# Half of a normalisation moved into the last step of an attention loop, and the last layer's loads brought forward

## The chip, the cores and the metric

The kernel runs on one core of a Trainium2 chip. Its time is the device time of one execution in microseconds (us). The engines are TensorE (PE; its weight loads are PEld), VectorE (DVE), ScalarE (ACT), GpSimd (POOL) and SyncE (SP), which issues the DMAs here. Each engine works through its own program in order, and semaphores tie the programs together.

## What is computed

Two transformer layers over x of shape (2, 1024, 256), all in float32. In each the input is normalised once, and an attention and a feed-forward part are added to it. Cut to what matters:

```python
xn = layernorm(x)
x = x + L0_attn(xn) + L0_ffn(xn)     # 16 heads, signed softmax, causal; table-coded weights
xn = layernorm(x)                    # "the second normalisation"
x = x + L1_attn(xn) + L1_ffn(xn)

def L1_attn(X):                      # it normalises once more, with gamma and beta
    Xn = layernorm(X) * gamma + beta
    Q, K, V = split(Xn @ W_in + b_in)
    K, V = rotary(K), rotary(V)
    A = 0.5 * sum_over_rows(K / norm(K) * V / norm(V)) + 0.5     # one row per batch
    return (A[:, None, :] * Q) @ W_out + b_out + X

def L1_ffn(x):                       # three-valued weights: -m, 0, +m, with m = mean |w|
    h = square(relu(x @ ternary(w_fc).T))
    return h @ ternary(w_proj).T
```

Each tensor multiplied in TensorE is split into an upper part and a lower part (names with hi and lo), and a product is three matmuls, hi*hi, lo*hi and hi*lo (`split_products`, lines 77 to 79).

## The kernel before, in words

Three blocks follow each other, each with a barrier of all engines at its end: `front_block` (first normalisation, first layer's feed-forward part), `heads_block` (first layer's attention) and `back_block` (the whole second layer). The running sum lies in `acc`, 16 tiles of 128 rows by 256: tiles 0 to 7 are batch 0, 8 to 15 batch 1. `xt_hi` and `xt_lo` hold the transposed normalised input.

**heads_block.** One unit is one head of one batch, 32 units in all. The program of each engine is written as a list of steps per slot, where a step names a unit by its distance d (-1: the unit before, 0: this one, 1: the next) and is left out when that unit does not exist. There are 34 slots, from `Unit(0, -1)` to `Unit(H, 0)`; in the last of them only the steps with d = -1 are left, so it drains unit (15, 1). The output of unit (15, 0), the last addition to batch 0, is added in the slot before. VectorE's steps in the last slot are `negate(-1, 7)`, `weights_lo(-1, 6)`, `z_lower(-1, 0)`, `weights_lo(-1, 8)`, `weights_lo(-1, 10)`, `reciprocals(-1)`, `z_lower(-1, 1)` and the four `add_out(-1, q)`. TensorE's are the last transpositions, the two `value_product`s and four `output(-1, q)`; each takes one of four PSUM banks in turn (`take_bank`), and so waits for the reader of what stood there: `output(-1, 3)` waits for `add_out(-1, 2)`, `output(-1, 1)` for `z_lower(-1, 1)`. The scores use two further PSUM tensors of two banks each. SyncE loads each head's weights and values from its own list of slots.

**back_block.** Four groups g of four tiles. VectorE's order is written by hand:

- `statistics(g)` (lines 1586 to 1599): variances; ScalarE's `roots(g)` (1432, 1433) follows, then VectorE's `normalise(g)` (1604, 1607) into `xn`.
- TensorE's `transposes(g)` (1814), ScalarE's `upper(g)` (1439), VectorE's `lower(g)` (1615) fill `xt_hi` and `xt_lo`.
- ScalarE's `scaled_weights` (1446 to 1453) wait for all small arrays; TensorE's `setup` (1822 to 1832) gives bias rows and the transposed query weights; VectorE's `bias_rows` adds them.
- `keys_values(g)`: per tile six matmuls on TensorE and one eviction on VectorE (1630), through three banks in turn, so that the product of tile t waits for the eviction of tile t - 3.
- `ternary_weights` (1637 to 1652): thresholds, then for each of two weight arrays m a comparison over 1280 columns (1649) and a combination (1652).
- Per batch: ScalarE's squares (1478), GpSimd's `cross_products` (1542 to 1547), VectorE's `products`, `differences`, `inverse_norms` (1661 to 1681), TensorE's `column_gate` (48 matmuls of one column, 1864), then `column_mix`, `gated_weights` and `gate_product`.
- The feed-forward part: `hidden(n)` for 20 pieces (TensorE 1901, 1902, ScalarE 1494 and 1505, VectorE 1715, 1720, GpSimd 1554), and eight `outputs(n)` (1925, 1926) with the additions (1735, 1741) and the stores.
- GpSimd adds `xn` to `acc` (1568) once all four groups are normalised.

The loads of the last layer (lines 1412 to 1421) are issued at the start of back_block.

## Time and profile before

| | |
|---|---|
| median of three timed runs | 1255.0 us (1254.68 to 1255.99) |
| the profiled execution's own time | 1251.14 us |
| its span, first to last instruction | 1249.4 us |
| granted TensorE clock, mean | 0.965 |
| busy: PE, DVE, ACT, POOL | 1173.8, 975.6, 959.2, 932.1 us |
| heads_block ends, back_block starts | 1108.5, 1108.8 us |

How to read it: a busy share over the whole span says little here, since the blocks have different limits. The heads fill most of the span at a period of 25.9 us a unit; the change lies in the last 165 us. There one reads what each engine was waiting for (in square brackets at the end of a line of the timeline: how long it idled before, and who released it), and the granted clock, where 1.00 is 2.4 GHz and 0.50 is 1.2 GHz.

### The profile page before, as it was taken

The page shows a single profiled execution, that of the slowest core. Times are in us where ns is not written, and L with a number is a line of the kernel's source. Part 1 is how long each engine was busy: PE and PEld are TensorE (multiplying, and loading weights), DVE is VectorE, ACT ScalarE, POOL GpSimd, SP SyncE. Part 2 cuts the span into 40 slices and gives each one's busy share as a digit, 9 for nine tenths or more (in the row PEclk, how much of TensorE's full clock was granted, in tenths as well). Part 3 has the DMA queues.
Part 4 walks back from the last instruction along what each step waited for, and adds up shares of the span by engine and source line. Part 5 has one row for each costly group of instructions (what it writes and reads, how often), then busy time and mean ns, then how long its engine had stood idle before and what let it go on. Part 6 is the DMA issues. An engine that isn't in the chain of part 4 may idle for free. (4 is left out here: it accounts for less than half of the span.)

```text
span 1249.4 us, 21007 instructions
## 1 busy us (share of the span) xinstructions
PE 1173.8 (94%) x6434; PEld 981.8 (79%) x6434; DVE 975.6 (78%) x2082; ACT 959.2 (77%) x2036; POOL 932.1 (75%) x941
## 2 busy tenths in 40 slices
PE   6999899769999999999999999999999999857998
PEld 4778788648888888888888888888888888635788
DVE  6777322258999999999989999999999999558665
ACT  3788523158999999999999999999999999935432
POOL 1544422378999999999999999999999999617211
PEclk9999999879999999999999999999999999978879
DMA  6444200101101011010110101101011001030001
GB/s 226 152 174 158 94 1 1 29 1 51 31 22 35 18 51 31 22 35 18 51 30 23 35 18 52 30 23 35 18 51 31 22 23 35 1 106 0 2 17 51
DMA packets 56205, 56.36 MB, mean 45 GB/s; under 512 B 2976, under 2 KB 44320, under 8 KB 56096
## 3 DMA queue, kind: packets, MB, share of 16 engines
q1 hardware_dynamic: 55280, 54.42, 13.7%
q8 instruction: 54, 0.88, 0.3%
q10 hardware_dynamic: 816, 0.60, 0.2%
q14 instruction: 55, 0.45, 0.1%
HBM read 36.14 MB, written 18.87 MB: 44 GB/s over the span
## 5 line engine op out<-in xcount | busy, mean ns | idle before, releaser
L983 POOL TENSOR_TENSOR a_g<-a_g,a_e 128x128 f32<-128x128 f32 (+7 forms) x256 | 362.2, 1432 | 5.4 <-ACT a_e L856 2.7
L1043 DVE CUSTOM_DVE_ANT_0 a_e<-a_scores,a_g 128x128 f32<-128x128 f32 (+7 forms) x256 | 189.8, 756 | 27.5 <-issue 13.4
L1072 DVE SCALAR_TENSOR_TENSOR a_rot_b<-a_bank,a_bias,a_sin 64x512 f32<-64x512 f32 x256 | 192.0, 750 | 3.7
L856 ACT ACTIVATE a_e<-a_e,a_nmax 128x128 f32<-128x128 f32 (+7 forms) x256 | 192.3, 778 | 0.0
L865 ACT ACTIVATE a_e<-a_g 128x128 f32<-128x128 f32 (+7 forms) x256 | 176.1, 688 | 13.0 <-POOL a_g L983 12.9
L1008 POOL TENSOR_TENSOR a_qk_lo<-a_rot_a,a_qk_hi 128x512 fp32r<-128x512 f32 x128 | 179.1, 1405 | 0.1
L1194 PE MATMUL a_bank<-ident,a_g 128*128 128x128 f32 x1152 | 169.6, 274 | 10.0 <-POOL a_g L983 4.0
L847 ACT ACTIVATE a_g<-a_scores 128x128 f32<-128x128 f32 (+7 forms) x256 | 162.7, 651 | 17.7 <-PE a_scores L79 13.9
L998 POOL TENSOR_TENSOR a_rot_a<-a_rot_a,a_rot_b 128x512 f32<-128x512 f32 x128 | 165.3, 1291 | 11.8 <-DVE a_rot_b L1072 11.7
L1194 PEld LDWEIGHTS a_bank<-ident,a_g 128*128 128x128 f32 x1152 | 136.1, 141 | 23.9 <-POOL a_g L983 8.6
L77 PE MATMUL a_scores<-a_qk_hi 128*128 128x512 f32 (+3 forms) x384 | 144.4, 376 | 6.3 <-DVE a_top L1043 4.2
L79 PE MATMUL a_scores<-a_qk_hi,a_qk_lo 128*128 128x512 f32 (+3 forms) x384 | 132.8, 346 | 0.0
L78 PE MATMUL a_scores<-a_qk_lo,a_qk_hi 128*128 128x512 f32 (+3 forms) x384 | 132.5, 345 | 0.0
L1126 DVE SCALAR_TENSOR_TENSOR acc<-a_bank,a_rec,acc 128x256 f32<-128x256 f32 x256 | 106.5, 478 | 28.4 <-PE a_bank L1237 28.4
L77 PE MATMUL a_bank<-xt_hi,a_w_hi 128*128 128x512 f32 x256 | 108.5, 424 | 7.8 <-DVE a_rot_b L1072 4.2
L1069 DVE SCALAR_TENSOR_TENSOR a_rot_a<-a_bank,a_bias,a_cos 128x512 f32<-128x512 f32 x128 | 95.3, 745 | 14.0 <-PE a_bank L79 10.0
L1086 DVE TENSOR_TENSOR a_wt_lo<-a_bank,a_wt_hi 128x512 fp32r<-128x512 f32 x128 | 87.8, 686 | 21.7 <-ACT a_wt_hi L900 21.6
L79 PE MATMUL a_bank<-xt_hi,a_w_lo 128*128 128x512 f32 x256 | 102.9, 402 | 0.0
L78 PE MATMUL a_bank<-xt_lo,a_w_hi 128*128 128x512 f32 x256 | 102.7, 401 | 0.0
L975 POOL TENSOR_SCALAR_AFFINE_SELECT a_g<-a_g 128x128 f32<-128x128 f32 x256 | 75.1, 297 | 36.4 <-ACT a_g L847 35.1
L877 ACT ACTIVATE a_qk_hi<-a_rot_a 128x512 fp32r<-128x512 f32 x128 | 79.4, 634 | 19.5 <-POOL a_rot_a L998 18.5
L77 PEld LDWEIGHTS a_scores<-a_qk_hi 128*128 128x128 f32 x384 | 73.5, 191 | 13.7 <-POOL a_qk_lo L1008 6.4
(232 smaller groups left out, 3067.7 us busy)
## 6 DMA issues: line engine op xcount, KB each, us to landing
v_scr<-f_v_out SPq DMA_DIRECT2D x64, 256.0 KB, 2.4
a_v<-v_scr SPq DMA_DIRECT2D x32, 512.0 KB, 4.1
a_raw<-in_w_qkv SPq DMA_DIRECT2D x16, 385.5 KB, 3.3
acc<-in_x SPq DMA_DIRECT2D x4, 512.0 KB, 7.3
a_raw_o<-in_w_o SPq DMA_DIRECT2D x16, 128.0 KB, 2.0
out<-acc SPq DMA_DIRECT2D x8, 256.0 KB, 2.2
f_raw_v<-in_w_qkv SPq DMA_DIRECT2D x3, 518.0 KB, 4.6
f_idx<-in_idx SPq DMA_DIRECT2D x2, 688.0 KB, 10.3
```

The costliest lines, as they stand in the source:

```text
L77: pe.matmul(out, whi, xhi, start=(i == 0), stop=False, **flags)
L78: pe.matmul(out, whi, xlo, start=False, stop=False, **flags)
L79: last = pe.matmul(out, wlo, xhi, start=False, stop=(i == n - 1), **flags)
L847: act.activation(g[:, j % 4, 0:(j + 1) * P], scores[j % 2][:, score_columns(j)], ACT.Sign).then_inc(sign_done, 1)
L856: act.activation(r, r, ACT.Exp, bias=nmax[:, w.batch, t:t + 1], scale=1.0).then_inc(exp_done, 1)
L865: act.activation(e[:, t % 4, 0:(t + 1) * P], g[:, t % 4, 0:(t + 1) * P], ACT.Abs, accum_out=den[:, w.batch, t:t + 1]).then_inc(sum_done, 1)
L983: pool.tensor_tensor(a, a, e[:, t % 4, 0:(t + 1) * P], ALU.mult).then_inc(mult_done, 1)
L998: pool.tensor_tensor(rot_a[:, m % 2, :], rot_a[:, m % 2, :], rot_b[:, m % 2, :], ALU.add).then_inc(rotsum_done, 1)
L1008: pool.tensor_tensor(qk_lo[:, w.batch, mat, r], rot_a[:, m % 2, :], qk_hi[:, w.batch, mat, r].bitcast(F32), ALU.subtract).then_inc(qklo_do ...
L1043: dve.tensor_tensor_reduce(e[:, j % 4, 0:(j + 1) * P], scores[j % 2][:, score_columns(j)], g[:, j % 4, 0:(j + 1) * P], SCALE, 0.0, ALU.mul ...
L1072: last = dve.scalar_tensor_tensor(out=rot_b[b:b + 64, m % 2, :], in0=ps[a:a + 64, :], scalar=bias[a:a + 64, mat:mat + 1], in1=sin[a:a + 64 ...
L1194: last = pe.transpose(bank[:, (k - a) * P:(k - a + 1) * P], g[:, t % 4, k * P:(k + 1) * P], ident[:, :])
```

## The change

1. `SecondNorm` gathers the second normalisation (statistics, roots, normalise, residual, transposes, upper, lower), with its tensors and semaphores made outside both blocks. Groups 0 and 1 (batch 0) are put into the last slot of the heads, into each engine's list; their transposes go through the four banks of the scores. Groups 2 and 3 stay in the last block.
2. `load_last_layer`: six loads (scaled weights' source, gamma and beta, biases, output weights) are issued by SyncE behind the slot `Unit(0, 1)` of the heads. The two feed-forward weights and the tables stay at the start of the last block.
3. Several tensors of the last block are laid over tensors of the heads or over ones that are no longer read; `xn` is two halves, the first over `qk_hi` of batch 0.
4. The orders in the last block are rewritten: evictions one tile at a time between other steps; the three-valued weights in four pieces, `negative(0)`, `ternary_weights(0)`, `negative(1)`, `ternary_weights(1)`, the latter two between the two column gates; `hidden(0)` of TensorE ahead of the first column gate; ScalarE's sums ahead of its upper parts; GpSimd's residual sums (groups 2, 3) behind its trigonometric products.

The methods of `SecondNorm` are those of before with the group's banks handed in. The core of the diff:

```diff
+    def normal(self, g):
+        return self.xn[g // 2][:, g % 2 * self.TG:(g % 2 + 1) * self.TG, :]
+    def residual(self, pool, g):
+        t = self.acc[:, self.rows(g), :]
+        pool.wait_ge(self.norm, g + 1)
+        pool.tensor_tensor(t, t, self.normal(g), ALU.add).then_inc(self.res_done, 1)
...
+        norm_banks = [s[:, a:a + CH] for s in scores for a in (0, CH)]
+        def drains(u):
+            return isinstance(u.h, int) and u.h == H
...  SyncE
             slot(Unit(0, 1))
+            load_last_layer(sp)
...  ScalarE, last slot
                 exp(0, 3); total(0, 1); weights_qk_hi(1); total(0, 2)
+                if drains(u):
+                    norm2.roots(act, 0)
+                    norm2.roots(act, 1)
...
                 exp(1, 0); sign(1, 3); weights_t(0, 10)
+                if drains(u):
+                    norm2.upper(act, 0, norm_banks)
+                    norm2.upper(act, 1, norm_banks)
...  GpSimd, end of the last slot
+                if drains(u):
+                    norm2.residual(pool, 0)
+                    norm2.residual(pool, 1)
...  VectorE, last slot
+                magnitudes(0, 0); negate(-1, 7); weights_lo(-1, 6)
+                if drains(u):
+                    dve.wait_ge(acc_done, 4 * (2 * H - 1))
+                    norm2.statistics(dve, 0)
+                rotate(1, 0); z_lower(-1, 0); negate(0, 0); weights_lo(-1, 8)
+                if drains(u):
+                    norm2.statistics(dve, 1)
...
                 rotate(1, 2); reciprocals(-1); magnitudes(0, 4); negate(0, 4); rotate(1, 3)
+                if drains(u):
+                    dve.wait_ge(scores_done, 8 * (2 * H - 1))
+                    norm2.normalise(dve, 0)
+                    norm2.normalise(dve, 1)
                 magnitudes(0, 5); z_lower(-1, 1); negate(0, 5); add_out(-1, 0); add_out(-1, 1)
+                if drains(u):
+                    norm2.lower(dve, 0, norm_banks)
                 add_out(-1, 2); magnitudes(0, 6); weights_lo(0, 4); negate(0, 6); add_out(-1, 3)
                 magnitudes(0, 7)
+                if drains(u):
+                    norm2.lower(dve, 1, norm_banks)
...  TensorE, last slot
+                transposes(0, 2); output(-1, 0); output(-1, 1)
+                if drains(u):
+                    pe.wait_ge(max_done, 8 * 2 * H)
+                    norm2.transposes(pe, 0, norm_banks)
+                output(-1, 2); transposes(0, 3); transposes(0, 4); score(0, 7); transposes(0, 5)
+                if drains(u):
+                    norm2.transposes(pe, 1, norm_banks)
+                output(-1, 3); score(1, 0); transposes(0, 6)
...  last block, ScalarE
-            roots(0)
             scaled_weights()
-            roots(1)
-            upper(0)
-            roots(2)
+            norm2.roots(act, 2)
+            norm2.roots(act, 3)
             query_weights()
-            upper(1)
-            roots(3)
-            upper(2)
             absolute_sums()
-            upper(3)
+            norm2.upper(act, 2, bank)
+            norm2.upper(act, 3, bank)
...  last block, GpSimd
-            pool.wait_ge(norm, G)
-            for g in range(G):
-                t = acc[:, chunk(g), :]
-                pool.tensor_tensor(t, t, xn[:, chunk(g), :], ALU.add).then_inc(res_done, 1)
...
             pool.tensor_tensor(cos2[:, :, :], cos2[:, :, :], xa[:, :, :], ALU.subtract).then_inc(trig, 1)
+            norm2.residual(pool, 2)
+            norm2.residual(pool, 3)
...  last block, VectorE (the order before: statistics(0) to differences(1), with ternary_weights
...  in one piece between keys_values(1) and keys_values(2))
+            norm2.statistics(dve, 2)
+            norm2.statistics(dve, 3)
+            norm2.normalise(dve, 2)
             bias_rows()
+            key_value(0)
+            norm2.normalise(dve, 3)
+            key_value(1)
+            key_value(2)
+            norm2.lower(dve, 2, bank)
+            key_value(3)
+            norm2.lower(dve, 3, bank)
+            key_value(4)
+            thresholds()
+            key_value(5)
+            negative(0)
+            key_value(6)
+            key_value(7)
+            ternary_weights(0)
+            for t in range(8, 12):
+                key_value(t)
             products(0)
+            key_value(12)
+            key_value(13)
             differences(0)
             inverse_norms(0)
+            key_value(14)
+            key_value(15)
+            hidden(0)
             column_sums(0)
             gated_weights(0)
-            hidden(0)
+            negative(1)
             hidden(1)
             products(1)
             hidden(2)
             hidden_lower(1)
+            ternary_weights(1)
+            hidden(3)
             differences(1)
             inverse_norms(1)
-            hidden(3)
             hidden(4)
...  last block, TensorE
-            transposes(0)
             setup()
-            transposes(1)
             keys_values(0)
-            transposes(2)
+            norm2.transposes(pe, 2, bank)
+            norm2.transposes(pe, 3, bank)
+            weight_sums()
             keys_values(1)
-            weight_sums()
-            transposes(3)
             keys_values(2)
             keys_values(3)
-            pe.wait_ge(tern, 5)
             pe.wait_ge(tlo_done, KT * G)
+            hidden(0)
             column_gate(0)
-            hidden(0)
+            hidden(1)
             column_mix(0)
-            hidden(1)
             hidden(2)
```

`hidden` on TensorE now waits for the first weight array alone (`tern` 3) and the first of the `outputs` for both (`tern` 5); GpSimd's `hidden_lower(2)` waits for `tern` 5, since the second array's comparison is written into the place of its result.

## Rows read from the trace of the kernel before

**Rows 1.** Stretches: from:to, length, busy PE, PEld, DVE, ACT, POOL; clock; DMA; GB/s
```profile
1145.00:1150.00 5.00, 2.02 (x9) 1.32 (x7) 4.96 (x5) 4.47 (x19) 4.84 (x4) 0.94 0.00 0
1150.00:1155.00 5.00, 0.00 (x0) 0.00 (x0) 4.96 (x4) 2.41 (x11) 4.84 (x3) 0.50 0.00 0
...
1200.00:1205.00 5.00, 2.12 (x9) 1.50 (x7) 1.69 (x4) 1.12 (x2) 0.91 (x1) 0.94 0.00 0
```
**Rows 2.** Chain of waits, last block: start, length, engine, tile and line
```profile
1111.10 6.41 DMA b_b_out<-in_b_out
1117.59 1.76 ACT b_w_g L1446 x2
...
1136.17 0.24 PE b_bank L77
...
1166.00 4.92 PE b_bank L1864 x48
...
1184.97 7.00 PE b_bank L1864 x48
```
**Rows 3.** Timeline of VectorE, last slot of the heads: start, length, instruction, idle before
```profile
1096.36 0.69 DVE L1086 TENSOR_TENSOR a_wt_lo<-a_bank,a_wt_hi 128x512 fp32r<-128x512 f32 x1 [1.23 <-ACT a_wt_hi L900]
...
1103.05 0.69 DVE L1112 TENSOR_TENSOR a_z_lo<-a_bank,a_z_hi 128x512 fp32r<-128x512 f32 x1 [5.89 <-ACT a_z_hi L919]
...
1107.66 0.88 DVE L1126 SCALAR_TENSOR_TENSOR acc<-a_bank,a_rec,acc 128x256 f32<-128x256 f32 x2 [1.12 <-PE a_bank L1237]
```
**Rows 4.** Timeline of TensorE, last slot of the heads
```profile
1094.72 1.19 PE L1194 MATMUL a_bank<-ident,a_g 128*128 128x128 f32 x8 [1.55 <-POOL a_g L983]
1097.26 0.47 PE L1214 MATMUL a_bank<-a_wt_hi,a_v_hi 128*128 128x512 f32 x1 [1.35 <-DVE a_wt_lo L1086]
```
**Rows 5.** Timeline of VectorE, last block
```profile
1108.85 1.41 DVE L1586 BATCH_NORM_STATS2 b_stats<-acc 128x6 f32<-128x256 f32 x4 [0.32 <-PEq L641]
...
1111.28 1.39 DVE L1586 BATCH_NORM_STATS2 b_stats<-acc 128x6 f32<-128x256 f32 x4
...
1113.89 1.38 DVE L1607 TENSOR_SCALAR b_xn<-acc,b_mv,b_rstd 128x256 f32<-128x256 f32 x4
...
1121.23 3.20 DVE L1607 TENSOR_SCALAR b_xn<-acc,b_mv,b_rstd 128x256 f32<-128x256 f32 x4
...
1145.81 1.92 DVE L1649 TENSOR_SCALAR b_ht_lo<-b_w_raw,b_nthr 128x1280 fp32r<-128x1280 f32 x1
1147.77 2.43 DVE L1652 SCALAR_TENSOR_TENSOR b_w_ter<-b_w_raw,b_thr,b_ht_lo 128x1280 fp32r<-128x1280 f32 x1
...
1177.00 3.33 DVE L1661 TENSOR_TENSOR b_kv<-b_kv 128x2048 f32<-128x2048 f32 x1
```
**Rows 6.** Timeline of GpSimd, last block
```profile
1120.96 2.34 POOL L1563 TENSOR_TENSOR b_w_lo<-b_w_g,b_w_hi 128x1024 fp32r<-128x1024 f32 x1 [10.70 <-ACT b_w_hi L1453]
```
**Rows 7.** Groups by line, 1108.8 to 1185: count, busy us, mean ns, idle before
```profile
L1630 DVE SCALAR_TENSOR_TENSOR b_kv<-b_bank,b_scale,b_b_kv 128x512 f32<-128x512 f32 x16 | 11.4, 746 | 4.5 <-PE b_bank L79 4.4
...
L1615 DVE TENSOR_TENSOR xt_lo<-b_bank,xt_hi 128x512 fp32r<-128x512 f32 x8 | 5.1, 682 | 0.8 <-ACT xt_hi L1439 0.8
...
L1439 ACT ACTIVATE xt_hi<-b_bank 128x512 fp32r<-128x512 f32 x8 | 4.4, 590 | 9.8 <-PE b_bank L1814 9.8
```
**Rows 8.** Timeline of ScalarE, start of the last block
```profile
1108.82 1.28 ACT L1432 ACT_TABLE_LOAD   x1 [5.80 <-PEq L641]
```
**Rows 9.** Timeline of TensorE, last block
```profile
1115.33 1.97 PE L1814 MATMUL b_bank<-ident,b_xn 128*128 128x128 f32 x8 [7.70 <-DVE b_xn L1607]
1119.99 3.78 PE L1822 MATMUL b_bank<-b_w_in,b_beta_bc 128*128 128x512 f32 x4 [2.69 <-ACT b_beta_bc L1450]
...
1155.20 0.79 PE L77 MATMUL b_bank<-b_w_hi,xt_hi 128*128 128x512 f32 x1 [8.18 <-DVE b_kv L1630]
```
**Rows 10.** DMA issues of SyncE, early in the heads
```profile
285.19 0.43 SPq L775 DMA_DIRECT2D a_v<-v_scr  x1
```
**Rows 11.** Timeline of ScalarE, same stretch
```profile
297.33 0.64 ACT L909 ACTIVATE a_v_hi<-a_v 128x512 fp32r<-128x512 f32 x1
```

More of the change, by code:

```diff
@@ L10 @@
 from contextlib import ExitStack
+from dataclasses import dataclass
 import concourse.bass as bass
@@ L1322, in back_block @@
         kvs = [sb(f"b_kv{b}", [P, TB, 2 * D]) for b in range(B)]
[L1324 to L1325 removed]
+        with nc.sbuf_tensor("b_w_g", [P, KT, 3 * D], F32) as w_g:
             pass
@@ L1428, in _ @@
         def _(act):
-            def roots(g):
-                act.wait_ge(var_done, g + 1)
-                act.activation(std[:, chunk(g)], veps[:, chunk(g)], ACT.Sqrt).then_inc(std_done, 1)
-                act.activation(scale[:, chunk(g)], sqs[:, chunk(g)], ACT.Sqrt).then_inc(std_done, 1)
-            def upper(g):
-                for kt in range(KT):
-                    n = KT * g + kt
-                    act.wait_ge(tr_done, n + 1)
-                    act.activation(xt_hi[:, kt, columns(g)], bank[n % 4][:, :], ACT.Copy).then_inc(thi_done, 1)
             def scaled_weights():
```

296 lines of the change are left out of this document (156 added, 140 removed).

## The prediction

> **What bounds the kernel now.** I read four views in this order: busy time by stretches, the chain of waits, each engine's timeline from 1090 us on, and the lines grouped over the last layer. The heads (up to 1108.5) are untouched but for their last slot and some loads, so all that matters lies behind 1090 us. Call the start of the last block t = 0; it is 1108.81 in this profile, and it ends 140.6 us later.
>
> The first thing to see is a hole: TensorE idles 7.70 us before 1115.33 and 2.69 before 1119.99 [rows 9]. The chain names the cause: a 6.41 us landing of the last layer's arrays, then ScalarE's scaled weights at 1117.59, t = 8.8 [rows 2]. The second thing is a queue on VectorE. Four statistics, four normalisations, both three-valued arrays and every eviction of a key/value tile share its program; TensorE waits 8.18 us for one eviction at 1155.20 (a whole ternary block stands ahead of it) and comes back at half clock: the grant is 0.94 in 1145 to 1150 and 0.50, or 1.2 GHz, in 1150 to 1155, and the first matmul after it takes 0.79 us [rows 1, 9]. The third is the pair of column gates, 48 thin products each, at 1166.00 (t = 57.2) and 1184.97 (t = 76.2) [rows 2]. Behind the second gate the change alters no order and no work, so **the time at which the second gate starts carries the whole forecast**.
>
> **Part 1: the last slot of the heads, what it costs.** In it only unit (15,1) drains. VectorE looks idle (5.89 us before 1103.05 [rows 3]), but its program is in order, and the pieces stand ahead of steps on the path.
> - Statistics of one group of four tiles cost 2.43 us (start 1108.85 to start 1111.28) [rows 5]. Group 0 starts about 1091.4 and ends 1093.9; z_lower (batch half 0) then runs from 1093.9 to 1094.6. Its bank's next writer is a transposition that waited for GpSimd until 1094.72 [rows 4]: hidden. Group 1 runs from 1095.2 to 1097.7. That pushes the last weights_lo from 1096.36 [rows 3] to 1097.7, and the second value product, which began at 1097.26 upon it [rows 4], to 1098.5: **+1.25 us**.
> - ScalarE's roots bring the table load forward: 1.28 us [rows 8], on an engine that has nothing else there, from 1096.8. The root of group 0 is there at 1098.3.
> - Normalising costs 0.2 + 1.38 us alone, but took 3.20 us where GpSimd subtracted w_lo from 1120.96 on [rows 5, 6]. Group 0 runs free, 1098.6 to 1100.1. It releases GpSimd's residual sum (as wide as w_lo, so 2.34 us [rows 6]), and that collides with group 1: 1.6 us free, 3.4 beside it, so it ends between 1101.8 and 1103.7. z_lower now starts at 1104.3 in place of 1103.05: hidden at both ends.
> - TensorE's transposes (eight cost 1.97 us at half clock [rows 9], half of that at full), ScalarE's upper parts (0.59 each) and VectorE's lower parts (0.68 each) [rows 7]: lower(0), 1.3 us, stands ahead of add_out 2, whose bank the last output product waits for. So it is exposed: add_out 2 ends 1109.2, the last output 1110.2, its addition 1111.15. lower(1), 1.25 us, comes last: 1112.4. Against the old end (1107.66 + 0.88 = 1108.5 [rows 3]) the heads end **3.9 us later**. Bounds: 2.5 if ScalarE and TensorE let the lower parts slide into the gaps; 6 if both statistics and group 1's 3.4 us are exposed as well.
>
> By the Trainium skill, ScalarE: Activation LUTs, section What ACT_TABLE_LOAD costs, a switch of set costs some 2.66 us with a drain behind the load. With that in place of the 1.28 us, the roots come 1.4 us later, group 1 may end at 1105.1, and the heads' end would be 0.8 us later still; no row here shows the drain, since the engine waited for VectorE in any case.
>
> **Part 2: loads moved into the heads.** Six issues follow a value load issued at 285.19 [rows 10], about 0.43 us each; the last of the same six took 6.41 us to land [rows 2]. The value load is first read at 297.33 [rows 11]; behind the six stands the load of the next output weights, whose old values have one head's work still before them. Zero at the low end; even 6.4 us on that value load would be covered by about 7 us. Without that cover it is 6 us at most, once. Later slots are not touched.
>
> **Part 3: the last block, hand-scheduled from rows.**
> - Scaled weights, beta and w_hi start at t = 0 in place of 8.8; setup's matmuls start at 2.4 (11.2 before: 1119.99 [rows 9]). That is the gain at the outset, 8.8 us. They ran at half clock (3.78 us for four wide matmuls [rows 9]) after the idle stretches; now 4.8 us of idle precede them. The 8.18 us hole ended at half clock and had it already in 1150 to 1155 [rows 1], so I take half clock again and the same 6.3 us up to the transposed query weights. First key/value product: t = 9.3, done 11.9 (slow set). At full clock it would be some 2.5 us sooner.
> - VectorE meanwhile does statistics 2 and 3 (to 4.9), normalise 2 (to 7.0, partly beside w_lo) and the bias rows. No normalisation of batch 0 is left: 2 x 2.43 + 2 x 1.6 = 8 us and four lower parts (2.7 us) are gone from it.
> - Four products, 6 x 0.233 = 1.4 us each [rows 2], to 15.9; transposes to 17.7; upper from 16.5, lower 2 to 18.3; one eviction 0.7 (0.75 with overlap [rows 7]); lower 3 to 20.3; eviction 4 to 21.0. Thresholds to 21.8, eviction 5, negative(0) 1.9 [rows 5] to 24.3, evictions 6 and 7 to 25.7, ternary(0) 2.43 [rows 5] to 28.1, evictions 8 to 11 to 31. The eighth eviction starts GpSimd's cross products just as ternary(0) runs, so I charge ternary its crowded 2.43, not less.
> - products(0): 3.33 beside GpSimd [rows 5], at most 2.8 free (2048 columns, where 1024 took 1.38); take 3.0, to 34.0. Evictions 12, 13 to 35.4, differences and inverse norms to 38.0. hidden(0) on TensorE fits in before. **First gate at t = 38.0 against 57.2.**
> - Between the gates lay 19.0 us. New there: negative(1) and ternary(1), 1.9 + 2.4, of which some 3 us fall into VectorE's old waits, while products(1), 3.33 then, meets no GpSimd work now (0.6 less or more). hidden(1) and column_mix find half clock after the thin gate, as before. Working through: gate ends 43.0; mix 45.4; gated weights 46.3; negative(1) 48.2; hidden(1), products(1), hidden(2) and its lower part 52.4; ternary(1) 54.6; hidden(3) 55.2; differences(1) with GpSimd's part released by ternary(1) 57.8; inverse 58.2. **Second gate at t = 58.2 against 76.2: -18.0.** Behind it, 64.4 us as before, with perhaps 0.3 us more where a longer idle stretch ahead of it (some 4 us) drops the clock earlier.
>
> By the Trainium skill, SBUF — State Buffer, section SBUF: two separate sides, the pair that VectorE and GpSimd share is an exclusive lock and the loser waits for the whole instruction. The 3.20 us of [rows 5] agree: w_lo ended at 1123.3 and four tiles of 0.35 us behind that give 1124.7, the row 1124.4. Charged at every meeting of the new order (normalise 3 beside the trigonometric products, ternary(0), products(0), differences(1)) it would put the second gate at 59 to 60.
>
> **The sum.** +3.9 + 0 - 18.0 + 0.3 = -13.8. Of the profiled execution (1251.1 us, span 1249.4) that makes 1237.3; the median of the timed runs is 1255.0, 3.9 above it, and I set the difference off against that: **1241 us**.
>
> **Rivals.**
> 1. *Full clock.* TensorE keeps its clock over the 4.8 us gap: setup 2.5 us shorter. For: in 1200 to 1205, with TensorE busy 2.12 us of 5, the grant is 0.94 [rows 1], so a gap of some 3 us did not lower it. Against: both longer gaps ended at half clock [rows 9]. Time: 1238.5. Chance 0.15.
> 2. *Crowding.* Instructions that read SBUF alone meet GpSimd at every place named: each costs 1 to 2 us, half of it hidden: +3 in the block, and up to 6 for the drain. -18 + 3 + 6 = -9 at the worst (1246), less where the drain is at 3.9 (1244). For: 3.20 against 1.38 [rows 5]. Against: GpSimd has less to do while VectorE is crowded, as half of its residual sum moved into the heads. Chance 0.16.
> 3. *The loads alone pay.* The queue of VectorE only moves, since hidden layers now stand between the gates with both halves of a ternary block; then the block gains its 8.8 us, the heads give 3.9 back: 1250. Against: the 8.18 us wait has a named cause that is split. Chance 0.06.
> 4. *Slower: the drain is serial.* In-order programs expose everything put into the last slot: statistics 4.9, normalise 5.0, transposes 2.0, upper 2.4, lower 2.6, table and roots 1.9, residuals 4.7 before the block's end: 23.5 us. It decides from 18 us on; at full price 1260. For: each piece is on an in-order program ahead of path steps. Against: three of five gaps are longer than the piece. Chance 0.04.
> 5. The change has no effect, as the second gate is held by something that did not move: none of its waits (products, differences, norms) is outside the moved programs. Chance 0.01.
>
> The forecast has 0.58. Range: from 1234 (rival 1 with the drain at 2.5, and 3 us where ternary(0) and products(0) run free) to 1249 (crowding at its worst and 3 us of rival 3). About 0.2% is what a measurement tells here: faster 0.94, same 0.02, slower 0.04.
>
> **What would show it.** The last block starts near 1112.7; ScalarE's scaled weights start with it, with no DMA in front; the last value product begins near 1098.5; in the last slot lower(0) stands in the chain. The block's first gate comes at t = 38, the second at 58, no wait of 8 us for an eviction is left, and from the second gate to the end there are 64 to 65 us. If the block starts before 1111.5 or after 1115, part 1 is wrong; if setup's four wide matmuls take 2 us and not 3.8, rival 1 holds; if the second gate is later than 60 with products(0) over 3 us, rival 2.

## The result, and the profile after

The changed kernel takes **1241.2 us** (median of 4 runs, 1240.31 to 1242.28); the kernel before, run beside it, 1255.2 us (4 runs, 1254.68 to 1255.99). The ratio is 0.9901 [0.9877, 0.9925]: 12.4 us faster, between 9.4 and 15.4. The two medians lie 14.0 apart. The profiled execution of the changed kernel took 1241.3 us, its span is 1239.6.

The table cuts both spans at points that can be read in a timeline or in the chain of waits: ScalarE's first step on the first values of the heads, the same step on the last unit's values, the start and the end of the second value product, the start of the last block, and the starts of the two column gates. Later tables use these marks too.

| us | before | after | difference |
|---|---|---|---|
| first step on values | 297.33 | 298.05 | |
| the same step, last unit | 1074.27 | 1074.85 | +0.6 in front of the change |
| second value product behind that | 22.99 | 25.42 | +2.43 |
| length of that product | 2.80 | 5.24 | +2.44 |
| from its end to the last block | 8.75 | 11.42 | +2.67 |
| last block to the first gate | 57.19 | 37.14 | |
| last block to the second gate | 76.16 | 58.28 | -17.9 |
| second gate to the end | 64.43 | 64.39 | 0.0 |
| **span** | 1249.4 | 1239.6 | -9.8 |

The heads' last slot costs 7.5 us in place of the 3.9 that I had worked out; the block between its start and the second gate gives 17.9, as forecast.

The timeline of VectorE, changed kernel, last slot of the heads (start, length, instruction, idle before; answers to [rows 3]):

```profile
1093.75 1.53 DVE L139 TENSOR_SCALAR l_quo<-l_mv 128x4 f32<-128x4 f32 x1
...
1099.29 0.68 DVE L1214 TENSOR_TENSOR a_wt_lo<-a_bank,a_wt_hi 128x512 fp32r<-128x512 f32 x1
1101.71 3.46 DVE L159 TENSOR_SCALAR l_xn<-acc,l_mv,l_rstd 128x256 f32<-128x256 f32 x4
...
1111.38 1.29 DVE L190 TENSOR_TENSOR xt_lo<-a_scores,xt_hi 128x512 fp32r<-128x512 f32 x2 [0.19 <-ACT xt_hi L183]
```

The timeline of GpSimd in the same stretch, and its w_lo in the block:

```profile
1092.91 2.35 POOL L1108 TENSOR_TENSOR a_g<-a_g,a_e 128x1024 f32<-128x1024 f32 x1 [0.24 <-ACT a_e L975]
...
1101.67 2.38 POOL L166 TENSOR_TENSOR acc<-acc,l_xn 128x1024 f32<-128x1024 f32 x1 [4.91 <-DVE l_xn L159]
...
1120.38 2.34 POOL L1663 TENSOR_TENSOR b_w_lo<-b_w_g,b_w_hi 128x1024 fp32r<-128x1024 f32 x1 [2.00 <-ACT b_w_hi L1557]
```

The four-column instruction at 1093.75 takes 1.53 us, where its like takes 0.17. It ends at 1095.28, and GpSimd's product, begun before it, ends at 1092.91 + 2.35 = 1095.26. The second normalisation takes 3.46 us beside the residual sum that the first one had released. By the Trainium skill, SBUF — State Buffer, section SBUF: two separate sides, the loser of the shared pair waits until the whole instruction of the winner is done. The trace agrees, down to an instruction four columns wide. Not every instruction of VectorE is held up so: the four wide reads just before it, from 1091.90 on, took 1.40 us beside GpSimd's products, and their like took 1.39 alone at 1096.88.

The timeline of TensorE there (answers to [rows 4]), with the first matmuls of the block:

```profile
1096.51 1.22 PE L1337 MATMUL a_bank<-ident,a_g 128*128 128x128 f32 x8 [2.74 <-DVE a_z_lo L1240]
...
1100.27 0.77 PE L1357 MATMUL a_bank<-a_wt_hi,a_v_hi 128*128 128x512 f32 x1 [2.53 <-DVE a_wt_lo L1214]
...
1119.40 3.53 PE L1884 MATMUL b_bank<-l_w_in,a_raw 128*128 128x512 f32 x4 [4.86 <-ACT a_raw L1554]
```

The busy time by stretches (columns as in [rows 1]):

```profile
1095.00:1100.00 5.00, 1.22 (x8) 0.84 (x8) 4.79 (x21) 4.24 (x11) 0.49 (x2) 0.87 0.00 0
1100.00:1105.00 5.00, 4.73 (x11) 3.80 (x12) 4.93 (x11) 0.17 (x2) 2.38 (x1) 0.50 0.00 0
```

TensorE now waits 2.74 and 2.53 us, with only 1.22 us of work between. Its grant is 0.50 (1.2 GHz) in the five microseconds behind that, and the first matmul of the product takes 0.77 us, 0.47 before [rows 4]. The prediction charged the delay and not this.

The chain of waits, last block (start, length, engine, tile and line; answers to [rows 2]):

```profile
1121.24 1.51 DVE l_quo L139
...
1124.73 0.61 DVE l_b_kv L1684
...
1125.67 0.51 PE b_bank L78
...
1150.21 1.40 DVE b_kv L1692 x2
...
1154.07 6.38 PE b_bank L1926 x48
...
1175.21 6.98 PE b_bank L1926 x48
```

No DMA stands in it. It starts with VectorE's statistics at 1116.97, and VectorE's bias row releases the first key/value product at 1125.67. The four-column instruction at 1121.24 is locked again, now by GpSimd's w_lo (1120.38 + 2.34 = 1122.72, against 1122.75). From there TensorE's products set the pace up to 1149, then two evictions and the differences that stood behind products(0). The timeline of VectorE shows the three wide instructions ahead of the first gate (answers to [rows 5]):

```profile
1139.21 0.88 DVE L1712 TENSOR_SCALAR b_ht_lo<-b_w_raw,b_nthr 128x1280 fp32r<-128x1280 f32 x1
...
1141.42 1.54 DVE L1717 SCALAR_TENSOR_TENSOR b_w_ter<-b_w_raw,b_thr,b_ht_lo 128x1280 fp32r<-128x1280 f32 x1
...
1147.02 3.27 DVE L1726 TENSOR_TENSOR b_kv<-b_kv 128x2048 f32<-128x2048 f32 x1
```

### The profile page after: what moved, and what is told of

Read it like the earlier page. It is cut to its first block and busy times, and to the rows that moved or that the text cites. A ratio compares the mean times of both kernels' runs of the same rounds, so it can differ in the third digit from the quotient of the medians.

```text
span 1239.6 us, 21038 instructions
## 1 busy us (share of the span) xinstructions
PE 1174.7 (95%) x6434; PEld 982.1 (79%) x6434; DVE 976.3 (79%) x2082; ACT 960.1 (77%) x2036; POOL 929.4 (75%) x941
## 5 line engine op out<-in xcount | busy, mean ns | idle before, releaser
L1197 DVE SCALAR_TENSOR_TENSOR a_rot_a<-a_bank,a_bias,a_cos 128x512 f32<-128x512 f32 x128 | 95.3, 745 | 14.2 <-PE a_bank L80 10.2
L1133 POOL TENSOR_TENSOR a_qk_lo<-a_rot_a,a_qk_hi 128x512 fp32r<-128x512 f32 x64 | 89.7, 1403 | 0.1
L1133 POOL TENSOR_TENSOR a_qk_lo<-a_rot_a,l_qk_hi 128x512 fp32r<-128x512 f32 x64 | 89.0, 1401 | 0.0
L1378 PE MATMUL a_bank<-a_wo_hi,a_z_hi 128*128 128x256 f32 x256 | 78.4, 306 | 1.7 <-DVE acc L1254 0.9
L78 PE MATMUL a_scores<-l_qk_hi 128*128 128x128 f32 (+2 forms) x192 | 72.4, 377 | 5.8 <-DVE a_top L1171 3.7
L477 POOL TENSOR_TENSOR f_ht_lo<-f_h,f_ht_hi 115x512 fp32r<-115x512 f32 (+1 forms) x24 | 31.0, 1291 | 62.2 <-ACT f_ht_hi L410 62.2
L1019 ACT ACTIVATE a_wt_hi<-a_bank 128x512 fp32r<-128x512 f32 x128 | 75.7, 591 | 1.0 <-PE a_bank L1337 1.0
```

Source lines behind the costliest of these rows:

```text
L78: pe.matmul(out, whi, xhi, start=(i == 0), stop=False, **flags)
L1133: pool.tensor_tensor(qk_lo[:, w.batch, mat, r], rot_a[:, m % 2, :], qk_hi[w.batch][:, mat, r].bitcast(F32), ALU.subtract).then_inc(qklo_do ...
```

## The experiments

My theory going in: the drain costs 7.5 us, of which 2.4 are VectorE's order and 2.4 the clock that TensorE loses in the gaps; early loads give the block 8.8 us; taking the drain's work and splitting the three-valued weights give the rest. Each verdict below is the timed median beside the kernel before on the same chip; executions of one kernel differ by several microseconds, so differences under 2 us are read from the marks. A mark comes from a single profiled execution, and the clock in it is the clock of that execution.

| kernel | time, us | ratio to before [95%] | block starts | clock of value product | first kv product | gate 1 | gate 2 | gate 2 to end |
|---|---|---|---|---|---|---|---|---|
| before (front's profile) | 1255.2 | | +34.54 | full | 18.77 | 57.19 | 76.16 | 64.43 |
| before_again | 1254.5 | 1.0009 [0.9994, 1.0025] | +34.66 | full | 18.86 | 57.25 | 76.38 | 61.25 |
| after_again | 1242.0 | 0.9912 [0.9883, 0.9941] | +42.19 | half | 8.66 | 37.09 | 58.08 | 64.18 |
| no_drain | 1245.3 | 0.9936 [0.9919, 0.9954] | +36.81 | half | 17.82 | 46.37 | 67.60 | 64.30 |
| loads_late | 1255.0 | 1.0011 [0.9998, 1.0025] | +42.18 | half | 20.26 | 49.80 | 70.03 | 65.80 |
| loads_late_free | 1253.1 | 0.9990 [0.9977, 1.0004] | +41.98 | half | 18.76 | 47.31 | 68.51 | 64.33 |
| keep_clock | 1240.3 | 0.9895 [0.9871, 0.9919] | +39.64 | full | 9.61 | 39.03 | 59.30 | 65.75 |
| early_steps_first | 1240.3 | 0.9902 [0.9868, 0.9937] | +39.45 | half | 9.48 | 39.06 | 59.29 | 65.78 |
| all_gaps | 1238.3 | 0.9884 [0.9852, 0.9916] | +35.78 | full | 9.49 | 38.97 | 59.25 | 65.82 |
| all_gaps_warm | 1230.7 | 0.9832 [0.9797, 0.9866] | +35.90 | full | 7.38 | 34.55 | 54.05 | 64.18 |
| tern_whole | 1241.8 | 0.9901 [0.9879, 0.9922] | +42.15 | half | 8.65 | 39.50 | 57.83 | 63.97 |
| before_filled | 1251.5 | 0.9976 [0.9955, 0.9997] | +34.55 | full | 16.86 | 57.18 | 76.31 | 61.31 |
| warm_gates | 1234.5 | 0.9849 [0.9821, 0.9877] | +35.88 | full | 7.37 | 37.41 | 56.04 | 62.73 |

"Block starts" counts from the last unit's step on the values, the four columns behind the clock from the block's start. The kernel before had medians of 1252.5 (19 runs), 1252.5 (8) and 1253.8 (19) beside the groups that follow.

### Both kernels again

> The kernel before, once more, for a second profile of it. The profiled execution before took 1251.1 us and the timed ones 1255.2. Theory A: executions of one program differ by some us in the front and the heads, so this profile shows a span between 1249 and 1254 with the last block (from its start to the end) at 140.6 us within 0.5. Theory B: the last block itself takes several us more in the timed runs: its length here is above 142.

> The changed kernel once more, beside the three below on one chip. Theory A (TensorE's clock falls or not in the gaps of the last slot and of the last block, from execution to execution): the time is 1239 to 1243, and the length from the last unit's first ScalarE step on the values (1074.85 before) to the block's start is 42.1 us if the second value product runs at 1.2 GHz, 39.7 if at 2.4. Theory B (nothing varies there): 42.1 always.

The code of each is unchanged. Its marks repeat within 0.25 us up to the second gate, and the changed kernel's last slot has the half clock again (42.19 us). But two things do not repeat. The first is the stretch in front: the same code reaches the first values anywhere from 295.8 to 300.4 us over all profiled kernels. The second is the second gate. The chain of waits of the kernel before, second profile:

```profile
1166.12 5.07 PE b_bank L1864 x48
...
1185.25 4.73 PE b_bank L1864 x48
```

The same 48 thin products took 7.00 us in the first profile [rows 2] and 4.73 here; the end follows 61.25 us behind the gate and not 64.43. The clock granted to the same program differs there, and with it 3 us. Neither theory for the kernel before had this: its last block took 137.6 us, and not 140.6 again or more than 142. Single executions of the kernel before spread from 1247.0 to 1257.7 us; the clock and the stretch in front are the parts of it that these profiles show.

### The drain taken out

```diff
 last slot of the heads, every engine
-    norm2.statistics, roots, normalise, residual, transposes, upper, lower of groups 0 and 1
 last block, VectorE
+            norm2.statistics(dve, 0); norm2.statistics(dve, 1)
+            norm2.normalise(dve, 0)
             norm2.statistics(dve, 2)
+            norm2.normalise(dve, 1)
+            norm2.lower(dve, 0, bank)
+            bias_rows()
             norm2.statistics(dve, 3)
             norm2.normalise(dve, 2)
-            bias_rows()
+            norm2.lower(dve, 1, bank)
...  last block, ScalarE, GpSimd and TensorE: roots, upper, residual and transposes of groups 0 and 1 likewise
```

> The changed kernel with groups 0 and 1 of the second normalisation put back into the last block; loads and orders as changed. The changed kernel's heads ended 7.5 us later for the drain. Theory A (my account by the trace): the heads end 7.5 us sooner again, and the last block needs about 7 us more (8 us of VectorE work and 2.7 us of lower parts, of which the setup hides some), so the time is within 2 us of the changed kernel's 1241. Rival (the drain costs 3.9, as predicted): 1244 to 1246.

1245.3 us: 3 to 4 us above the changed kernel. The second gate comes 9.3 us later (67.60), the block starts 5.4 us earlier. So between these profiles the drain's work was worth 9.3 us in the block and cost 5.4 in the heads: it pays, and little. My theory (within 2 us of 1241) missed. The rival's time came, but not by its reason, a drain at 3.9 us: what I had wrong was the block, where I expected 7 us. The heads did not fall back all the way to +34.54, though the last slot is the old one. TensorE's timeline and two stretches of this kernel:

```profile
1096.96 1.66 PE L1314 MATMUL a_bank<-ident,a_g 128*128 128x128 f32 x8 [1.55 <-POOL a_g L1102]
1099.60 0.76 PE L1334 MATMUL a_bank<-a_wt_hi,a_v_hi 128*128 128x512 f32 x1 [0.97 <-DVE a_wt_lo L1205]
```

```profile
1095.00:1100.00 5.00, 2.47 (x13) 1.75 (x12) 2.19 (x4) 4.17 (x9) 2.14 (x2) 0.73 0.00 0
1100.00:1105.00 5.00, 5.00 (x14) 3.70 (x14) 0.00 (x0) 0.00 (x0) 0.00 (x0) 0.58 0.00 0
```

The product ran at half clock. The clock had fallen before the 0.97 us of idle time ahead of it: the eight transpositions took 1.66 us, behind the same wait of 1.55 us for GpSimd after which they took 1.19 in the kernel before [rows 4]. So the same order of instructions lost its clock in one execution and kept it in another, and the drain's gaps are not needed for the fall. They do seem to make it regular: all five profiles with these gaps unfilled have the product at half clock, and of the seven with the old gaps two have it (this one and early_steps_first). How often it falls in the timed executions isn't known. A part of the drain's 7.5 us may thus not be its own: with both products at half clock it is 5.4.

### The last layer's loads put back

```diff
 slot 0 of the heads' loop, SyncE
-            load_last_layer(sp)
 start of the last block, SyncE
+            load_last_layer(sp)
```

> The changed kernel with the six loads of the last layer at the start of the last block again. Theory A (the loads' 8.8 us stood on the path and nothing else covers them): the first gate comes 8 to 9 us later, time 1249 to 1250. Rival (VectorE's statistics and normalisation, 7.8 us at the block's start, cover most of it): +2 to +4, 1243 to 1245.

1255.0: all of the gain is gone, 13 us, and neither the 8 to 9 of my theory nor the 2 to 4 of the rival. The timeline of VectorE shows why:

```profile
1126.82 1.40 DVE L132 BATCH_NORM_STATS2 l_stats<-acc 128x6 f32<-128x256 f32 x4 [8.83 <-DMA l_b_out<-in_b_out]
```

VectorE's wait for the small arrays stands first in the changed block, where all statistics are queued behind it. The edit had moved the loads and not the wait. So the next kernel also moves that wait:

```diff
-            dve.wait_ge(small_in, SMALL)
             norm2.statistics(dve, 2)
             norm2.statistics(dve, 3)
             norm2.normalise(dve, 2)
+            dve.wait_ge(small_in, SMALL)
```

> The changed kernel with the six loads at the start of the last block, and VectorE's wait for them behind its statistics and first normalisation instead of ahead of them (the run before this one had it ahead, and so held 7.8 us of VectorE work behind the DMA). Theory A (TensorE's and ScalarE's setup behind the loads is the path): the first key/value product at t = 17 to 18, the first gate 8 to 9 us later than in the changed kernel, time 1249 to 1251. Rival (VectorE's work covers the loads once it may): 1243 to 1245.

1253.1 us, still 11 to 12 above the changed kernel, with the first gate at 47.31: 10.2 us later, where I expected 8 to 9. The wait has only moved to ScalarE, whose roots stand behind the scaled weights, and from there back to VectorE:

```profile
1128.45 0.18 DVE L155 RECIPROCAL l_rstd<-l_std 128x4 f32<-128x4 f32 x1 [7.13 <-ACT l_std L149]
1128.67 5.60 DVE L159 TENSOR_SCALAR b_xn<-acc,l_mv,l_rstd 128x256 f32<-128x256 f32 x4
```

Without the early loads the drain and the new orders bring nothing that can be measured (0.9990 [0.9977, 1.0004]). The changed program is laid out for weights that are there at t = 0. The parts do not add up: loads without the drain give 7 to 8 us (no_drain), the drain without the loads 0 to 1, both 11 to 12.

### The clock in the last slot

The edit adds filler: transposes whose result nobody reads, which only keep TensorE busy.

```diff
                 transposes(-1, 8); transposes(-1, 9); project(1, Q0)
+                if drains(u):
+                    pe.wait_ge(max_done, 8 * 2 * H)
+                    fill(pe, 18)    # 18 transposes of ident into a free bank
                 transposes(-1, 10); transposes(-1, 11)
+                if drains(u):
+                    fill(pe, 18)
```

> The changed kernel with 18 idle transposes put into each of TensorE's two gaps in the last slot of the heads (they write a bank that is not in use). Theory A (the second value product ran at 1.2 GHz because of the gaps, 12 matmuls at 0.43 us in place of 0.23): they run at 0.23 and the heads end 2.3 us sooner, time 1239. Rival (the product is slow for another reason, or the clock is not raised by this): 12 matmuls at 0.43, 1241.

The product runs at full clock and the slot is 2.4 us shorter: the 2.44 us were the clock. Yet the time is 1240.3, and not 1239: no more below the changed kernel (1241.2 and 1242.0) than the scatter (1238.0 to 1243.3 here). The timeline of TensorE:

```profile
1102.16 0.48 PE L1361 MATMUL a_bank<-a_wt_hi,a_v_hi 128*128 128x512 f32 x1 [0.48 <-issue]
...
1118.92 3.78 PE L1894 MATMUL b_bank<-l_w_in,a_raw 128*128 128x512 f32 x4 [4.86 <-ACT a_raw L1564]
...
1126.06 0.77 PE L78 MATMUL b_bank<-b_w_hi,xt_hi 128*128 128x512 f32 x1 [0.91 <-DVE l_b_kv L1694]
```

The first key/value product now starts at half clock (0.77 us, 0.51 in the changed kernel), and both gates come later, by 1.9 and 1.0 us, and the stretch behind them is 1.4 longer: 2.4 us in all. It looks as if a clock kept in one place were given back in the next. The next section's early_steps_first speaks against that: its value product is at half clock, and yet its block runs the same way (timeline of TensorE):

```profile
1118.20 3.78 PE L1892 MATMUL b_bank<-l_w_in,a_raw 128*128 128x512 f32 x4 [4.86 <-ACT a_raw L1562]
...
1125.21 0.77 PE L78 MATMUL b_bank<-b_w_hi,xt_hi 128*128 128x512 f32 x1 [0.78 <-ACT b_wq_t L1570]
```

Its gates come at 39.06 and 59.29 and its end 65.78 us behind the second, against 39.03, 59.30 and 65.75. So **the 2.4 us in the block do not hang on whether the value product kept its clock.** All three kernels with the early loads and the drain, a last slot shorter than the changed kernel's and no filler in the block (these two and all_gaps) show them. Why the clock then falls later, in the block's first microseconds, stays open.

### The order of VectorE in the last slot

```diff
+    statistics(g) split: statistics_a (the four wide reads), statistics_b (the rest)
 last slot, VectorE
-    norm2.statistics(dve, 0) behind weights_lo(-1, 6); norm2.statistics(dve, 1) behind weights_lo(-1, 8)
+    norm2.statistics_a(dve, 0) behind weights_lo(-1, 6); norm2.statistics_b(dve, 0) behind weights_lo(-1, 8)
+    norm2.statistics(dve, 1) ahead of norm2.normalise(dve, 0)
 last slot, GpSimd
+    pool.wait_ge(norm2.norm, 2)
     norm2.residual(pool, 0)
```

> The changed kernel with VectorE's statistics moved into its own gaps: of group 0 the four wide instructions stay, the small ones come behind weights_lo(-1, 8); group 1 comes behind the last weights_lo; GpSimd's residual sum of group 0 waits for group 1's normalisation too. Theory A (the statistics' order and the shared port of a 4-column instruction with GpSimd delay the second value product by 2.4 us, the clock by 2.3 more): the product begins 22.9 to 23.2 us behind that ScalarE step, as in the kernel before (25.4 in the changed one), and the time falls by 2.4 us, or by 4.8 if the clock then stays up: 1236 to 1239. Rival (the statistics are covered and only the lower parts cost): 1241.

The value product begins at +23.07, where it began before the change: the 2.43 us were VectorE's order, the lock and the statistics of group 1 together. How they divide is only read from the trace (1.36 us for the lock). The timeline of VectorE:

```profile
1097.45 0.17 DVE L145 TENSOR_SCALAR l_quo<-l_mv 128x4 f32<-128x4 f32 x1
...
1103.15 1.38 DVE L165 TENSOR_SCALAR l_xn<-acc,l_mv,l_rstd 128x256 f32<-128x256 f32 x4
```

Both instructions that were locked now run free, 0.17 and 1.38 us for 1.53 and 3.46. The product is at half clock all the same (4.95 us), with the same idle times before it (1.55 and 0.97 us) as in the kernel without the drain. Timed, it is 1.7 us faster than the changed kernel, less than the 2.4 that I expected; both kernels' executions overlap, so the marks alone carry this.

```diff
 last slot, VectorE (on top of the edit above)
-    add_out(-1, 1); lower(0); add_out(-1, 2); ...; negate(0, 6); add_out(-1, 3)
+    add_out(-1, 1); add_out(-1, 2); ...; negate(0, 6); lower(0); add_out(-1, 3)
 last slot, TensorE
-    output(-1, 0); output(-1, 1); norm2.transposes(pe, 0, norm_banks); output(-1, 2)
+    output(-1, 0); norm2.transposes(pe, 0, norm_banks); output(-1, 1); output(-1, 2)
```

> The same, and lower(0) now stands between the third and the fourth addition, where VectorE waited 1.1 us, and the first transposes between the first and the second output product, where TensorE waited 0.8 us. Theory A: another 1.2 to 1.6 us less than the kernel above; the heads then end 1.5 to 2 us later than in the kernel before at the same clock. Rival (lower(0) only pushes the fourth addition by what it took from the third): no more than 0.3 us.

The block starts at +35.78, 1.2 us later than in the kernel before at the same clock: the third part of the cost, 2.67 us, was two lower parts in front of steps on the path. Here only the last of them is left. Against the run before, the slot is 3.7 us shorter; 2.1 of these are no merit of the edit, as the product ran at full clock here with the same instructions ahead of it, and 1.5 are, as my theory had it. Timed it is 2.0 us. And of the 6.4 us that the slot has won against the changed kernel's second profile, the timed runs show 3.7. The block gives back 2.8 of it (1.2 by the second gate, 1.6 behind it): setup's four wide matmuls take 3.78 us and the first product starts at 9.49. So the next kernel holds the clock at the block's start:

```diff
 last slot, TensorE (on top of the two edits above)
                 output(-1, 3); score(1, 0); transposes(0, 6)
+                if drains(u):
+                    pe.wait_ge(norm2.tlo_done, 2)
+                    fill(pe, 10)
 last block, TensorE
+            18 transposes of ident into bank[6]
             setup()
 last block, VectorE
             norm2.statistics(dve, 2)
-            norm2.statistics(dve, 3)
-            norm2.normalise(dve, 2)
-            bias_rows()
+            norm2.statistics_a(dve, 3)
+            bias_rows()
+            norm2.statistics_b(dve, 3)
+            norm2.normalise(dve, 2)
```

> The same, with 10 idle transposes at the end of TensorE's last slot and 18 at the start of its last block, and in the last block the bias rows ahead of group 3's small statistics. Theory A (setup and the first key/value products run at 1.2 GHz for the idle time before them): the four wide matmuls of setup take 1.9 us in place of 3.5, the first key/value product begins 6.5 to 7.5 us after the block's start in place of 8.7, the first gate comes 3 to 4 us sooner, the time falls by 3 to 4 us more. Rival (VectorE, not TensorE, sets the first product and the gate): 0 to 1 us.

**1230.7 us, the fastest version of the study**: 0.9832 [0.9797, 0.9866] of the kernel before, and 7.5 us less than the run before it (6.6 between the profiled executions), twice the 3 to 4 that I expected. The timeline of TensorE and the chain of waits:

```profile
1112.95 1.98 PE L1900 MATMUL b_bank<-l_w_in,a_raw 128*128 128x512 f32 x4 [0.28 <-ACT a_raw L1569]
...
1117.85 0.47 PE L78 MATMUL b_bank<-b_w_hi,xt_hi 128*128 128x512 f32 x1 [1.63 <-ACT b_wq_t L1577]
```

```profile
1145.02 4.73 PE b_bank L1942 x48
...
1164.52 6.74 PE b_bank L1942 x48
```

Setup takes 1.98 us in place of 3.78, the first matmul of the first product 0.47 in place of 0.77, and the first gate 4.73 in place of 5.50. The 2.1 us at the first product have grown to 4.4 at the first gate: in all_gaps the first 13 matmuls of the key/value products ran at half clock (0.43 us each behind the first, by the chain of waits; 0.23 here). Up to there I was near. What I had not counted are 0.8 us between the gates and 1.6 behind the second, where the gate itself took 6.74 us for 8.35. The kernel also moves the bias rows forward on VectorE. No run parts that from the filler, so the 7.5 us belong to both.

### The three-valued weights in one piece

```diff
             ternary_weights(0)
+            negative(1)
+            ternary_weights(1)
             for t in range(8, 12):
...
             gated_weights(0)
-            negative(1)
...
-            ternary_weights(1)
             hidden(3)
```

> The changed kernel with both three-valued arrays in one piece ahead of the ninth eviction again; everything else as changed. The second array's two instructions took 0.88 and 1.54 us there. Theory A (they fit on VectorE in either place): the first gate comes 1.5 to 2.5 us later, the distance between the gates is 2 us shorter, the time is within 1 us of 1241.5. Rival (the splitting is what removed the 8 us wait): a wait of TensorE of over 3 us for an eviction is back, time 1244 to 1247.

1241.8 us, the changed kernel again, as my theory had it. The timeline of TensorE has a wait for an eviction back:

```profile
1150.46 0.50 PE L78 MATMUL b_bank<-b_w_hi,xt_hi 128*128 128x512 f32 x1 [3.17 <-DVE b_kv L1692]
```

It is 3.17 us, as the rival said, but the rival's time of 1244 to 1247 did not come. The first gate is 2.4 us later; between the gates 2.7 us are gone in return. Splitting the weights moves VectorE's work from one side of the first gate to the other and is worth nothing by itself.

### The old kernel with filler, and filler ahead of the gates

```diff
 the kernel before, TensorE: transposes of ident into a free bank
+    10 and 8 in the last slot of the heads, 46 at the start of the last block, 18 ahead of setup(),
+    60 ahead of the twelfth key/value tile
```

> The kernel before with idle transposes in TensorE's gaps: 18 in the last slot of the heads, 46 and 18 ahead of the last block's first transposes and of its setup, 60 in the gap of 8.2 us. Theory A (half clock after idle stretches costs the kernel before several us, by chance more or less): setup's four wide matmuls 1.9 us in place of 3.8, the products behind the 8.2 us gap at 0.23 us each, time 1247 to 1250 and a narrower spread than before's 1247 to 1257. Rival (VectorE alone sets that block): 1252 to 1255.

The chain of waits and the timeline of TensorE:

```profile
1167.06 5.09 PE b_bank L1881 x48
```

```profile
1120.24 1.98 PE L1837 MATMUL b_bank<-b_w_in,b_beta_bc 128*128 128x512 f32 x4 [0.78 <-ACT b_beta_bc L1461]
```

Setup is at full clock and the first product 1.9 us earlier, but the first gate stands where it stood (57.18 behind the block's start, 57.25 in the second profile of the unfilled kernel): there VectorE's queue sets it. The time is 1251.5, outside both my 1247 to 1250 and the rival's 1252 to 1255: 2.2 us below the kernel before by the medians, and by the interval (0.9976 [0.9955, 0.9997]) anything from 0.4 to 5.6. None of it shows in the marks. So filler was worth little here, where TensorE does not set the pace. The spread didn't shrink either: 1245.2 to 1256.1.

```diff
 the fastest version, TensorE
             hidden(0)
+            30 transposes of ident into bank[3]
             column_gate(0)
...
+            pe.wait_ge(h_done, 4)
+            18 transposes of ident into bank[3]
             column_gate(1)
```

> The fastest kernel so far (1230.7) with 30 and 18 idle transposes ahead of the two column gates as well. Theory A (the second gate takes 6.7 to 8.4 us since the clock falls before or in it, and what follows runs at half clock): the second gate takes 4.7 us and the way from it to the end 61 to 62.5 us in place of 64.2, time 1228 to 1229. Rival (thin matmuls lower the clock whatever stands ahead of them): the gate takes over 6.5 us, time 1230 to 1232.

The second gate's 48 products take 5.50 us in place of 6.74, and the distance to the end is 1.45 us shorter; I expected 4.7 and 1.7 to 3.2. The first gate comes 2.9 us later, behind the 30 transposes. From the last unit's mark to the end it is 0.5 us more than in all_gaps_warm. The timed median is 1234.5, above the 1230.7 that it was to beat, but the two were timed on different chips and the ratios' intervals overlap: what is shown is that it brings nothing, not that it costs 4 us. The chain of waits:

```profile
1164.87 5.50 PE b_bank L1942 x48
1170.37 0.72 PE b_bank L1980
1171.09 0.43 PE b_bank L1981
```

The first wide matmul behind the gate still takes 0.72 us: the clock fell in or behind the thin products here too, with 18 idle transposes ahead of them.

## Why the prediction was right or wrong

**The forecast** (1241, faster) came, and so did the 1241.2 measured; but two errors lie in it that cancel, and that it came out so close is luck. The sum was -13.8 us off the profiled execution; the profiles give -9.8, and 3.6 of the 4.0 between them are the last slot of the heads. I carried that sum over to a median 3.9 us above the profiled execution, and this wasn't earned: the profiled execution of the kernel before was simply one of its lower ones. With the sum right (-9.8) and the same carrying over I would have said 1245. Timed once more beside eight runs of the kernel before, the change is worth 11.0 us by the ratio, between 7 and 15, and 10.5 by the medians; the 14 of the first medians was at the high end.

**Part 1, the step that failed.** "The heads end 3.9 us later", bounds 2.5 to 6: it was 7.5. The block started at 1116.93, outside my own limit of 1115.
- *"Group 1 runs from 1095.2 to 1097.7 ... +1.25 us"*: +2.43. Group 0's small instruction was locked behind GpSimd's product for 1.4 us. I had looked for the lock at wide instructions alone. Early_steps_first shows the two together: with both groups' steps moved the 2.43 are gone.
- *The value product at its old length*: 2.44 us too short. TensorE's two gaps of 2.5 us and more ended at half clock, and the sum had no term for that. My rival 1 held that a gap of some 3 us doesn't lower the clock, on one row [rows 1]. Keep_clock shows the price (2.5 us); no_drain and early_steps_first show that the clock can fall there without the gaps too.
- *Lower(0) in front of add_out 2 and lower(1) at the end*: 2.65 forecast, 2.67 measured. The mechanism and the size held; all_gaps wins the first of the two back.
- *Normalisation of group 1 and residual sum collide, hidden*: they collide (3.46 us against 3.4) and are hidden.
- *Table load on an idle ScalarE*: held. The timeline of ScalarE, changed kernel:

```profile
1098.39 1.28 ACT L149 ACT_TABLE_LOAD   x1
1099.68 0.21 ACT L149 ACTIVATE l_std<-l_veps 128x4 f32<-128x4 f32 x1
```

The function starts 1.29 us after the load did. The Trainium skill, ScalarE: Activation LUTs, section What ACT_TABLE_LOAD costs, has 2.66 us with the drain. This row shows no drain behind the load, and VectorE came to the first root only at 1100.00, when it was already there. So the load cost nothing, as the sum by the row had it.

**Part 2** held: ScalarE's first step on values comes at 298.05 (297.33 before; 299.24 in loads_late, which doesn't have the loads there), and from it to the last unit's it is 776.8 us, 776.9 before.

**Part 3** came out at 58.3 for a forecast of 58.2, and the first gate at 37.1 for 38.0. Not every term under it was right. The first product was released by VectorE's bias rows and not by the transposed query weights (8.7 against 9.3). Negative(0) and ternary(0) ran free, 0.88 and 1.54 us, where I had charged 1.9 and 2.43 as crowded. Behind that TensorE set the pace, not VectorE's queue, so the 2 us saved there came to nothing. Setup at half clock (3.53 us, 3.78 charged) and products(0) (3.27, 3.0 charged) were near enough. Between the gates 21.1 us lay, 20.2 forecast; the first gate itself took 6.38 us for the 5.0 charged. So the 58.3 is again a sum of misses that cancel. By no_drain the block's 17.9 us are 8.6 for the loads and orders and 9.3 for the drain.

**The rivals.** Rival 1 (full clock) didn't come in the changed kernel; all_gaps_warm against all_gaps shows what it would have been worth, with the bias rows moved as well: 5.2 us up to the second gate and not 2.5. Rival 2 (crowding) was half true: the lock cost the drain some 1.2 us beyond my sum and the block nothing on balance. Rival 3 gave the loads all the credit, a block that gains 8.8 us and a time of 1250. It is refuted by the block's 17.9 us, but was right in part: the loads and orders without the drain give 7 to 8 us of 11 to 12 (no_drain), and the drain and the orders without the loads give nothing (loads_late_free). Rival 4, the serial drain at 23.5 us, is refuted: 7.5 us, and 1.2 when the pieces stand in the right gaps. Rival 5 is refuted.

## What to carry to other kernels

Work that is put into an engine's gaps costs what it delays in program order, plus what the delay does to TensorE's clock: count the gaps that it opens on TensorE, not only the microseconds that it adds. Put the long reads ahead and every short step with a consumer behind the path's own step; look for GpSimd at the small instructions too. And where TensorE sets the pace behind an idle stretch, a few idle transposes ahead of the real work (28 here) can be worth as much as a rearrangement: 7.5 us here together with the moved bias rows, against 3.7 for both reorderings of the last slot. Where another engine sets the pace, they moved no gate.

## What the runs showed of the hardware that wasn't expected

- An instruction of VectorE four columns wide took 1.53 and 1.51 us in place of 0.17, ending with GpSimd's instruction on the shared pair each time (1095.28 and 1095.26; 1122.75 and 1122.72).
- The same program gets different clocks in different executions: 48 thin products took 7.00 us in one and 4.73 in another, and the end came 3 us sooner.
- The clock fell ahead of the value product in all five profiles with unfilled gaps of 2.7 us and 1.7 to 2.5 us before it. With the old gaps (1.55 us, then 1.35 or 1.45 where the clock held) it held in five profiles and fell in two, though no_drain has the last slot of the kernel before, and early_steps_first up to there that of all_gaps. The gaps alone don't tell which.
- In keep_clock, early_steps_first and all_gaps the clock fell only once the block had begun (the grant in the 2 us ahead of it is 1.00, and 0.70 in the changed kernel), and the first matmul of the first key/value product took 0.77 us for 0.51 in the changed kernel. It did so whether the value product had run at full clock or at half.
- Executions of the unchanged kernel lie between 1247.0 and 1257.7 us in 60 runs, those of the changed one between 1240.3 and 1242.9 in 9.
